# A pre-norm layer with 16 routed experts: the shared expert's second layer moved ahead of the routed blocks

### Which function is being tuned?

```python
x = x + attention(layernorm(x))            # linear feature map, causal softmax; untouched by the change
xf = layernorm(x)                          # per core [2048, 1024]
logits = xf @ gate_w.T                     # 16 experts, top 2, weights normalised
gatew = (one_hot(topk_idx, 16) * topk_w[..., None]).sum(1)
for e in range(16):                        # DFF = 512
    h = silu(xf @ w1[e].T + b1[e]) * (xf @ w3[e].T + b3[e])
    y = y + gatew[:, e:e + 1] * (h @ w2[e].T + b2[e])
hs = silu(xf @ sw1.T + sb1) * (xf @ sw3.T + sb3)   # shared expert, hidden width 1024
y = y + hs @ sw2.T + sb2
x = x + y
```

### Which lines change?

The tensor work of the shared second layer and VectorE's additions of it into `xres` now stand between the shared first layer and the routed blocks. Its weights `SW2`, its hidden activations and the transposed gates need room then: the lanes' buffers move (the third lane's `W13` to `fmB`, whose layout becomes one token chunk after the other), the gates are turned during the shared first layer, and `b2` is loaded early. All 8192 columns of the experts' first layers are cast ahead, so `gather_hidden` is one indirect DMA of bf16 in place of two. The third lane's `W13` is gathered after tile 11 of the shared second layer. The combine at the end is the 16 tiles of `experts_out` alone.

```diff
--- before
+++ after
@@ -19,7 +19,7 @@
 DFF = 512
 NE = 16
 FDFF = 1024
-AHEAD, AHEAD_DMAS = 7168, 4
+CAST_DMAS = 4
 
 RFF_SCALE = math.sqrt(2.0 / 64.0) * math.sqrt(math.exp(-0.5))
 MAGS = [math.sqrt(abs((-1.0) ** m / math.factorial(m)) + 1e-10) for m in range(5)]
@@ -53,7 +53,7 @@
     "L0_ffn_b1": [NE, DFF], "L0_ffn_b3": [NE, DFF], "L0_ffn_b2": [NE, D], "L0_ffn_sb2": [D],
 
     "wv": [128, 8192], "woT": [128, 8192],
-    "w13a": [NE * 128, AHEAD], "w13b": [NE * 128, 8192 - AHEAD], "w2": [NE * 128, 4096],
+    "w13": [NE * 128, 8192], "w2": [NE * 128, 4096],
     "sw13": [2, 128, 8192], "sw2": [128, 8192],
 }
 
@@ -118,7 +118,7 @@
     out = nc.dram_tensor("out", [N, D], F32, kind="ExternalOutput").ap()
     W = {k: nc.dram_tensor(k, shp, F32, kind="ExternalInput").ap() for k, shp in WEIGHT_SHAPES.items()}
 
-    w13_bf = nc.dram_tensor("w13_bf", [NE * 128, AHEAD], BF16, kind="Internal").ap()
+    w13_bf = nc.dram_tensor("w13_bf", [NE * 128, 8192], BF16, kind="Internal").ap()
     ln2_dr = nc.dram_tensor("ln2_dr", [N, D], BF16, kind="Internal").ap()
     y_dr = nc.dram_tensor("y_dr", [NSLOT, D], F32, kind="Internal").ap()
 
@@ -212,14 +212,14 @@
     xT = [hbuf[:, 2048:3072], hbuf[:, 3072:4096]]
     hT = [hbuf[:, 4096:4608], hbuf[:, 4608:5120]]
     bsil = [hbuf[:, 5120:5376].bitcast(F32), hbuf[:, 5376:5632].bitcast(F32), scr8[:, 0:128], scr8[:, 128:256]]
-    W13 = [warena[:, 8192:16384], fmA[:, 0:8192], warena[:, 0:8192]]
-    W2 = [warena[:, 16384:20480], fmA[:, 8192:12288], fmA[:, 12288:16384]]
-    SW2 = warena[:, 0:8192]
+    W13 = [fmA[:, 0:8192], warena[:, 0:8192], fmB[:, 0:8192]]
+    W2 = [fmA[:, 8192:12288], warena[:, 16384:20480], fmA[:, 12288:16384]]
+    SW2 = warena[:, 8192:16384]
     SHARED_AT = (8192, 0)
     yall = fmA[:, :].bitcast(F32)
     ssil = [hbuf[:, 4096:5120].bitcast(F32), pPT[:, 0:1024].bitcast(F32)]
-    gateT = [xg[3], xg[0]]
-    b2all = xg[1]
+    gateT = hbuf[0:32, 0:2048]
+    b2all = pPT[:, 1024:2048]
     brow0 = pPT[0:1, 0:1024]
     lnT_3d = [fmA[:, c * 4096:(c + 1) * 4096].rearrange("p (d t) -> p d t", t=512) for c in range(4)]
 
@@ -270,6 +270,13 @@
 
     def ybanks(ts):
         return (psC, psD) if ts % 2 == 0 else (psF, psH)
+
+    def sybanks(ts):
+        return (psC, psF) if ts % 2 == 0 else (psG, psB)
+
+    def hs(fcg, t0, t1):
+        at = t0 // 512 * 4096 + fcg * 512 + t0 % 512
+        return fmB[:, at: at + t1 - t0]
 
 
 
@@ -397,9 +404,9 @@
             return ap.rearrange("p (a b) -> p a b", b=2048)
 
         def cast_ahead(x):
-            for c0 in range(0, AHEAD, AHEAD // AHEAD_DMAS):
-                c1 = c0 + AHEAD // AHEAD_DMAS
-                e.dma_start(out=w13_bf[x * 128:(x + 1) * 128, c0:c1], in_=W["w13a"][x * 128:(x + 1) * 128, c0:c1]
+            for c0 in range(0, 8192, 8192 // CAST_DMAS):
+                c1 = c0 + 8192 // CAST_DMAS
+                e.dma_start(out=w13_bf[x * 128:(x + 1) * 128, c0:c1], in_=W["w13"][x * 128:(x + 1) * 128, c0:c1]
                             ).then_inc(landed("ahead"), 16)
 
         def cast_shared(half):
@@ -407,15 +414,23 @@
             e.dma_start(out=pieces(warena[:, at:at + 8192]), in_=pieces(W["sw13"][half])
                         ).then_inc(landed(f"sw13_{half}"), 16)
 
-        for x in range(0, 11):
+        for x in range(0, 10):
             cast_ahead(x)
         e.wait_ge(*pe.of("pv", 11))
         cast_shared(0)
-        for x in range(11, 13):
+        for x in range(10, 12):
             cast_ahead(x)
         e.wait_ge(*pe.of("pv", NTT - 1))
         cast_shared(1)
-        for x in range(13, NE):
+        for x in range(12, 14):
+            cast_ahead(x)
+        for i in range(7):
+            e.wait_ge(landed(f"ln2s{i}"), LN2_STORES[i])
+        e.dma_start(out=b2all[0:16, :], in_=W["L0_ffn_b2"]).then_inc(landed("b2"), 16)
+        e.dma_start(out=b2all[16:17, :], in_=W["L0_ffn_sb2"][None, :]).then_inc(landed("b2"), 16)
+        e.wait_ge(*pe.of("sh3", 0, 3, 3))
+        e.dma_start(out=pieces(SW2), in_=pieces(W["sw2"])).then_inc(landed("sw2"), 16)
+        for x in range(14, NE):
             cast_ahead(x)
 
         lim = e.to_reg(N - 1)
@@ -429,10 +444,7 @@
 
         def gather_hidden(s):
             b, lane = block_of(s), s % LANES
-            e.indirect_dma_start(out=W13[lane][:, 0:AHEAD], out_offset=None, in_=w13_bf,
-                                 in_offset=bass.IndirectOffsetOnAxis(ap=widx[:, b:b + 1], axis=0),
-                                 bounds_check=lim, oob_is_err=False).then_inc(landed(f"w13_{lane}"), 16)
-            e.indirect_dma_start(out=W13[lane][:, AHEAD:8192], out_offset=None, in_=W["w13b"],
+            e.indirect_dma_start(out=W13[lane], out_offset=None, in_=w13_bf,
                                  in_offset=bass.IndirectOffsetOnAxis(ap=widx[:, b:b + 1], axis=0),
                                  bounds_check=lim, oob_is_err=False).then_inc(landed(f"w13_{lane}"), 16)
 
@@ -442,8 +454,6 @@
                                  in_offset=bass.IndirectOffsetOnAxis(ap=widx[:, b:b + 1], axis=0),
                                  bounds_check=lim, oob_is_err=False).then_inc(landed(f"w2_{lane}"), 16)
 
-        for i in range(7):
-            e.wait_ge(landed(f"ln2s{i}"), LN2_STORES[i])
         e.memset(xg[0], 0.0).then_inc(*pool.tick("xz", 0))
         e.memset(xg[1], 0.0).then_inc(*pool.tick("xz", 1))
         e.wait_ge(*dve.of("gidx"))
@@ -451,23 +461,23 @@
         gather_x(0)
         gather_x(1)
         e.wait_ge(*dve.of("widx"))
-        e.wait_ge(landed("ahead"), 16 * AHEAD_DMAS * NE)
-        e.wait_ge(*pe.of("sh3", 0, 3, 3))
+        gather_output(1)
+        e.wait_ge(landed("ahead"), 16 * CAST_DMAS * NE)
+        e.wait_ge(*pe.of("sh3", 1, 1, 3))
         gather_hidden(0)
-        gather_output(0)
         e.wait_ge(*pe.of("bsel"))
         e.memset(xg[2], 0.0).then_inc(*pool.tick("xz", 2))
         e.memset(xg[3], 0.0).then_inc(*pool.tick("xz", 3))
         e.wait_ge(*pool.last())
         gather_x(2)
         gather_x(3)
-        e.wait_ge(*pe.of("sh3", 1, 1, 3))
+        e.wait_ge(*pe.of("sh3", 1, 2, 3))
+        gather_output(0)
+        e.wait_ge(*pe.of("sh3", 1, 3, 3))
         gather_hidden(1)
-        e.wait_ge(*pe.of("sh3", 1, 2, 3))
-        gather_output(1)
-        e.wait_ge(*pe.of("sh3", 1, 3, 3))
+        gather_output(2)
+        e.wait_ge(*pe.of("sy", 11))
         gather_hidden(2)
-        gather_output(2)
         e.wait_ge(*pe.of("btr", 0))
         gather_x(4)
         for s in range(NBLK):
@@ -480,12 +490,6 @@
             if 1 <= s and s - 1 + LANES < NBLK:
                 e.wait_ge(*pe.of("by", s - 1))
                 gather_output(s - 1 + LANES)
-            if s == NBLK - 3:
-                e.wait_ge(*pe.of("bh", s, 1))
-                e.dma_start(out=pieces(SW2), in_=pieces(W["sw2"])).then_inc(landed("sw2"), 16)
-        e.wait_ge(*pe.of("btr", NBLK - 1))
-        e.dma_start(out=b2all[0:16, :], in_=W["L0_ffn_b2"]).then_inc(landed("b2"), 16)
-        e.dma_start(out=b2all[16:17, :], in_=W["L0_ffn_sb2"][None, :]).then_inc(landed("b2"), 16)
 
         for i in range(NY):
             e.wait_ge(*y_stored(NBLK - 1 - i))
@@ -748,6 +752,17 @@
                 max_rows(3)
             attend(qi)
 
+
+        def turn_gates(b4):
+            if b4 == 0:
+                e.wait_ge(*dve.of("gw"))
+                e.wait_ge(*dve.of("idf"))
+                e.wait_ge(*act.of("lnev", 2, NTT - 1))
+            else:
+                e.wait_ge(*act.of("gtev", b4 - 1))
+            transposes([psE_f[0:16, i * 128:(i + 1) * 128] for i in range(4)],
+                       [gatew[:, (b4 * 4 + i) * 16:(b4 * 4 + i + 1) * 16] for i in range(4)],
+                       idf).then_inc(*pe.tick("gtr", b4))
 
         for half in range(2):
             HB = SHARED_AT[half]
@@ -800,6 +815,8 @@
                             m = e.matmul(psC[:, 192 + fc_ * NBLK: 192 + (fc_ + 1) * NBLK],
                                          b3nat[:, fc_ * 128:(fc_ + 1) * 128], onehot, start=True, stop=True)
                         m.then_inc(*pe.tick("bsel"))
+                    if 24 <= j < 28:
+                        turn_gates(j - 24)
 
 
         def block_transpose(s):
@@ -813,12 +830,14 @@
         def block_hidden(s, w):
             w13, bank = W13[s % LANES], hidden_bank(s, w)
             if w == 0:
-                e.wait_ge(landed(f"w13_{s % LANES}"), 32 * (s // LANES + 1))
+                e.wait_ge(landed(f"w13_{s % LANES}"), 16 * (s // LANES + 1))
                 e.wait_ge(*act.of("xtev", s))
                 if s >= 2:
                     e.wait_ge(*dve.of("hm", s - 2, 3))
             elif s >= 1:
                 e.wait_ge(*act.of("bsi", s - 1, 3))
+            else:
+                e.wait_ge(*dve.of("sye1", NTT - 1))
             for fc in range(4):
                 m = group(bank[:, fc * 128:(fc + 1) * 128],
                           [(w13[:, w * 4096 + dc * 512 + fc * 128: w * 4096 + dc * 512 + (fc + 1) * 128],
@@ -837,44 +856,36 @@
```

(104 more changed lines are left out.)

### Where does the old version spend its time?

The page is one execution under the profiler, slowest core; times in us unless marked ns, Lnnn a source line. Parts: engine busy times, 40 slices in busy tenths (PEclk is TensorE's granted clock), DMA queues, the critical chain, the costliest instruction groups (busy, mean ns, idle before and its releaser), DMA issues.

```text
span 875.4 us, 16699 instructions; the slowest of 8 cores (836.8 to 875.4 us)
## 1 busy us (share of the span) xinstructions
PE 720.5 (82%) x6036; PEld 424.1 (48%) x6036; DVE 393.0 (45%) x762; ACT 247.9 (28%) x508; POOL 266.9 (30%) x304
## 2 busy tenths in 40 slices
PE   1467899999799999898887598659889879878983
PEld 1233333334445444444775476547667667653331
DVE  5865734437655476321232133213332333344877
ACT  2567413354442421112232122112222222220000
POOL 0570000000010300042454255435554555314540
PEclk9879999999999999999899899889999999999997
DMA  8999999999979999988669998992792797977997
GB/s 261 261 154 107 110 117 110 105 111 122 145 109 171 140 135 116 110 210 204 155 213 252 209 248 211 266 193 89 234 240 86 222 254 242 231 170 261 304 305 306
DMA packets 54127, 163.92 MB, mean 187 GB/s; under 512 B 19817, under 2 KB 19945, under 8 KB 49440
## 3 DMA queue, kind: packets, MB, share of 16 engines
q0 software_dynamic: 39136, 115.45, 73.4%
q1 hardware_dynamic: 10368, 33.25, 10.5%
q10 hardware_dynamic: 4544, 14.16, 4.4%
HBM read 328.50 MB, written 66.58 MB: 451 GB/s over the span
## 4 chain that ended last, share of the span: by engine, by line
PE 56%; DMA 20%; issue 9%; DVE 8%; POOL 3%; ACT 3%; another core or an unknown queue 0%; DVEq 0%; SPq 0%; ACTq 0%; POOLq 0%
PE psA L539 8%; PE psB L539 7%; DMA warena<-w,hbuf 6%; DMA fmA<-y_dr,hbuf 5%; PE psG L539 4%; DMA fmA<-w,hbuf 4%; DMA warena<-w13b,hbuf 3%; PE psC L551 3%; PE psH L539 3%; PE psD L539 3%; PE psD L552 3%; PE psE L558 3%; PE psF L689 2%; PE psF L551 2%; DMA biasf<-biases 2%
## 5 line engine op out<-in xcount | busy, mean ns | idle before, releaser
L539 PE MATMUL psB<-hbuf,warena 128*128 128x128 bf16 x992 | 64.9, 223 | 13.0 <-issue 7.9
L407 POOL DMA_DIRECT2D warena<-sw x2 | 1.1, 548 | 223.7 <-PE psE L558 223.7
L539 PEld LDWEIGHTS psB<-hbuf,warena 128*128 128x128 bf16 x992 | 59.5, 100 | 19.3 <-issue 17.0
L426 POOL DMA_INDIRECT stage<-ln_dr,hbuf x24 | 24.1, 1006 | 108.8 <-DVE hbuf L1435 58.7
L499 POOL DMA_INDIRECT fmA<-y_dr,hbuf x32 | 33.7, 1053 | 54.9 <-DVE xres L1473 22.5
L1045 ACT COPY hbuf<-psE 128x1024 bf16<-128x1024 bf16 x47 | 48.3, 1027 | 2.2 <-PE psE L558 1.8
L539 PE MATMUL psA<-hbuf,warena 128*128 128x128 bf16 x512 | 35.3, 234 | 13.7 <-DMA warena<-w13b,hbuf 12.2
L558 PE MATMUL psE<-idbf,stage 128*128 128x128 bf16 x304 | 27.1, 235 | 22.8 <-DVE stage L1124 20.9
L1458 DVE SCALAR_TENSOR_TENSOR hbuf<-psB,hbuf 128x128 bf16<-128x128 f32 x32 | 9.8, 347 | 78.2 <-PE psB L539 55.3
L432 POOL DMA_INDIRECT warena<-w_bf,hbuf x31 | 30.6, 988 | 44.6 <-PE psB L539 13.4
L539 PEld LDWEIGHTS psA<-hbuf,warena 128*128 128x128 bf16 x512 | 33.8, 106 | 18.6 <-issue 16.2
(11 more groups left out here) (386 smaller groups left out, 1763.8 us busy)
## 6 DMA issues: line engine op xcount, KB each, us to landing
w_bf<-w13a POOLq DMA_DIRECT2D x64, 448.0 KB, 77.8
y_dr<-hbuf SPq DMA_DIRECT2D x16, 512.0 KB
y_dr<-pPT SPq DMA_DIRECT2D x16, 512.0 KB
out<-xres ACTq DMA_DIRECT2D x16, 512.0 KB, 9.4
y_dr<-scr SPq DMA_DIRECT2D x15, 512.0 KB
warena<-sw POOLq DMA_DIRECT2D x3, 2048.0 KB, 16.9
xres<-x_in SPq DMA_DIRECT2D x4, 1024.0 KB, 25.3
xres<-x_in ACTq DMA_DIRECT2D x3, 1024.0 KB, 18.8
```

Source lines behind the costliest of these rows:

```text
L426: e.indirect_dma_start(out=xg[s % NX], out_offset=None, in_=ln2_dr, in_offset=bass.IndirectOffsetOnAxis(ap=gidx[:, b:b + 1], axis=0), boun ...
L539: m = e.matmul(ps, l, r, start=first and i == 0, stop=final and i == n - 1)
```

### How long did it take before?

| | |
|---|---|
| time, three runs | 878.53, 913.7, 933.96 us (median 913.7) |
| the profiled execution's own time | 877.19 us |
| its span, slowest core (the others) | 875.4 us (836.8 to 872.0) |
| PE busy, share of the span | 720.5 us, 82% |
| DVE / ACT / POOL busy | 45% / 28% / 30% |
| DMA moved | 163.92 MB, mean 187 GB/s |
| chain that ended last | PE 56%, DMA 20%, issue 9%, DVE 8% |
| shared first layer ends, routed blocks start | about 411 us |
| routed blocks (first matmul to last copy out of PSUM) | 411.4 to 787.6 us |
| first gather of the combine | 791.54 us |
| last addition of the combine starts | 871.12 us |

### What did the forecast say?

The prediction took DMA to bound the end after the blocks (81 us of transfers) and PE to be busy ahead of them. Its sum was 877 + 62 - 4 - 12 - 4 = 919 us; it expected 920 us, 898 to 946.

### Did it help?

Change in run time: +3.6%.

The kernel after took 912.0 us (909.87 to 915.57, 4 runs). Against the kernel before, run beside it, the ratio is 1.0364, 95% interval 1.0297 to 1.0431: slower by 3.6%. The median of 913.7 us given for the kernel before holds executions in a slower state of the chip, in which some cores run at a lower clock; the ratio compares fast executions alone, and in those the kernel before took 878.53 and 882.11 us.

A forecast was written before the change was run, and what follows sets the result against it.

The forecast's parts named there:

- hidden under the combine's transfers: After the blocks: the combine moves 25.2 MB at 309 GB/s, 81 us, and the shared second layer costs nothing beside it.
- The price of the move: Ahead of the blocks: 16 tiles of 18 matmuls at 0.22 us add 62 us on PE, with nothing free to hide them.
- The tail: Combine at the end: VectorE adds less per tile, which trims the last tiles by an estimated 4 us.
- the blocks and their entry: Routed blocks: 12 us back from smaller reads, shorter DMA waits and the clock, 4 us from entering with full lanes.
- the pitch of an undisturbed block: Routed blocks: undisturbed, two x gathers released by adjacent blocks stand 6.87 us apart, so 47 blocks could take 323 us.
- the room in 376 us of blocks: Routed blocks: about 53 us of the 376 us are stalls for expert weights and the slower clock after them.
- priced the whole cast by bytes: Routed blocks: a new expert's reads shrink from 1.75 + 0.5 + 2 MB to 2 + 2 MB, 6% less.
- The head start: Ahead of the blocks: they start 62 us later, so prefetching can fill the lanes; 4 us for entering with lanes full.
- the strongest way to the other side: Routed blocks: head start clears the stalls' backlog, 50 us or more back, time about 877 us; within 2% had chance 0.09.

### Why was the prediction right?

**Where the time came from.** The forecast was 919 us, and the profiled execution took 915.57 us, the median of the four 912.0 us. The prediction said that the shared second layer was hidden under the combine's transfers behind the blocks and would be exposed ahead of them, and this is the main cause of the result. With 14 of its 16 products per tile left out, the kernel before took 1.0015 times as long (0.9977 to 1.0053), nothing saved; with the same products left out, the kernel after started its blocks 34 us earlier and took 896.0 us in place of 912.0. In the traces the stretch from the shared first layer to block 0 grew from 8.0 to 70.2 us, while the combine went from 79.6 us with 63.7 us of PE work beside it to 77.2 us with none: it moves 307 and 319 GB/s, with or without PE.

**The price of the move.** Forecast were 62 us, from 16 tiles of 18 matmuls at a pitch that was given as 0.22 us (which makes 63; 62 belongs to the unrounded 0.215); measured 62.2 us more in that stretch, in which PE waited for nothing. A tile took 4.09 us where the matmuls alone give 3.9, and the old 8.0 us held short waits and stops of PE that the new stretch lacks, so the agreement is partly luck. In addition the shared first layer ended 5.0 us later on the slowest core and 3.0 us in the mean of all, which the prediction left out; the transposes of the gates stand in it now, but no run isolated them.

**The tail.** Forecast were 4 us off for VectorE's lighter load; measured 2.1 us on the slowest core and 4.6 us in the mean. That VectorE's load is the reason was not tested.

**The blocks: the size was off, and so was half of the reason.** Forecast was that the blocks and their entry return 16 us; they returned 27.0 us on the slowest core and 25.0 us in the mean. This put the sum of 919 us too high, by 11 us on the slowest core, of which the later end of the shared first layer took 5 us back; that these two cancel in part is luck. Two steps of it missed:

- The prediction took 6.87 us from one gather to the next for the pitch of an undisturbed block. It was not undisturbed: between these two gathers PE stood still for 1.09 us in the middle of a group of matmuls, with no wait in the program there. The profile files such a stop under "issue", and cores 0 to 3 of the kernel before had 25 to 38 us of them each. Without stops the groups of the kernel after stand 5.8 us apart (582.70, 588.45, 594.37 us), so the room in 376 us of blocks was 376 - 47 x 5.8 = 103 us, not 53. The stop in the kernel before, and then two such groups of the kernel after:

```profile
703.80 1.83 PE L539 MATMUL psB<-hbuf,warena 128*128 128x128 bf16 x30 [1.09 <-issue]
```

```profile
582.70 1.95 PE L543 MATMUL psB<-hbuf,fmB 128*128 128x128 bf16 x32
...
588.45 1.95 PE L543 MATMUL psA<-hbuf,fmA 128*128 128x128 bf16 x32
```

- It priced the whole cast by bytes, 6% less to read per expert, and put the effect of having one gather less at nothing. With the last 1024 columns gathered as f32 again and everything else of the change kept, the kernel took 942.4 us in place of 912.0, and its blocks 345.3 us in the mean of the eight cores. With the gather split in two, both parts bf16, they took 333.6 us, and 330.0 us in the kernel after. So the f32 source cost 11.7 us of the blocks and the second gather 3.6 us. But the second gather works on one half of the chip: there the blocks took 11.2 us longer and the kernel 922.9 us in place of 912.0, and on the other half they were 4.0 us shorter. In the kernel before, the slowest core is on the half with the stops. The two gathers were measured on different chips, so these parts are good to a few us.

The head start is in the 16 us of the forecast with the smaller reads, and no run gives its share exactly: the move alone gave the blocks 9.7 us in the mean, and the kernel after, with 34 us less of a head start, lost 12.7 us there, a part of it at a lower clock. The two parts of the change need each other. Beside the 9.7 us of the move, the whole cast alone (with the shared weights issued early enough) gave the blocks 3.2 us, and both together gave 25.0 us. The cast alone made the kernel slower by 0.8% to 2.5%, because the first expert gather was issued 34.6 us later, behind the last cast, and the first blocks then waited for their weights; ahead of them the shared second layer hides that, as the prediction said.

**Why the strongest way to the other side did not come.** It was that the blocks would give back 50 us. They gave 27: on core 1 the named waits for DMA grew from 31.5 to 46.5 us as the stops went, and on cores 4 to 7, which had no stops, they only fell from 47.8 to 41.2 us. PE without stops runs into waits for transfers that the stops had covered: with the whole cast alone the stops of cores 0 to 3 fell from 30.2 to 1.3 us and their DMA waits rose from 26.8 to 50.9 us. In the worst stretch of the kernel after, DMA was at a share of 0.99 with PE busy 13.2 of 25 us.

### What carries over to other kernels?

Tensor work that lies beside a stretch bound by transfers can cost nothing; before moving it, look for what else could fill that stretch, because the transfers stay when the work leaves. A head start for prefetching is worth only what the later stages waste waiting: here 34 us bought at most 13. When several descriptor gathers in a row feed a stage, count them as well as their bytes, and look at idle time inside a group of matmuls, where no semaphore can be the reason, before calling a stretch undisturbed.

### What did the runs show of the hardware?

PE stopped for about 1 us at a time in the middle of groups of matmuls, without any wait in the program, in the kernels that issue three indirect weight gathers per block, and not in those with two: 24.8 to 38.0 us in all per core on cores 0 to 3 before, at most 2.3 us per core after. It struck one half of the chip only, cores 0 to 3 in the kernel before and the one with the f32 gather put back, cores 4 to 7 in the one with the split bf16 gather, which ran on another chip. On that other chip cores 4 to 7 were also the slower half of the kernel before, at 869 against 859 us, so the side seems to belong to the chip and not to the kernel; why one half, and what PE lacks then, stays open.

What comes just ahead of a stop can be read from the traces. Of 133 stops in the middle of a group on cores 0 to 3 of the kernel before (idle PE of over 0.15 us, pieces within 2 us counted as one), 121 began within 1.5 us of the start of a third gather's issue, and 131 of 138 on cores 4 to 7 of the kernel with the split gather. Whether the count of gathers does it, or the short rows of the additional one, no run separates. The Trainium skill says under "Runtime: NRT & Kernel Launch", Instruction fetch mechanics, that instructions are fetched in blocks of 16 KiB by DMA and that a block's boundary is mostly hidden. The traces agree on the size (50 packets, 0.82 MB on the instruction queue, in the kernel before and after alike). These fetches are not what the stops follow: 42 of the 133 stops lie within 1.5 us of one, where some 30 fetches in 370 us would by chance meet about a quarter. The Trainium skill's page "DMA: Bandwidth & Descriptors", SWDGE vs HWDGE vs iDMA, says that GpSimd writes the descriptors of its DMAs into rings in SBUF; whether these writes or the engines' reading of them get in PE's way no run here can show.

PE's granted clock was 0.55 in the stretch of the shared second layer with 4 of its 18 matmuls per tile left, and 1.00 with all of them; a matmul of 512 columns took 0.60 and 0.38 us.

A gather that casts f32 to bf16 on the way, for an eighth of the columns of each expert, made the blocks 11 to 13 us longer than the same gather from bf16, although for the latter 8.4 MB more had to be read and 4.2 MB more written to cast them ahead.
